# Column tiles of TensorE in a chunked recurrence: 32-token blocks for five levels, compact scores, state and norms from PSUM

### What does this kernel compute?

```python
def step(S, inputs):                      # per head, S is 64 x 64
    r_t, k_t, v_t, w_t = inputs
    kv = k_t[..., :, None] * v_t[..., None, :]
    out_t = einsum('bhn,bhnm->bhm', r_t, u * kv + S)
    S = kv + w_t[..., :, None] * S
    return (S, out_t)
_, outs = jax.lax.scan(step, S0, (rh, kh, vh, wh))
out = (out - mean) * rsqrt(var + EPS) * ln_gamma + ln_beta    # per head
x = x + (out * g) @ W_o.T
x = x + (layernorm(x) @ sum(factors)) / sqrt(8) + bias
```

### What was edited?

Levels 0 to 4 compute, of each channel block, only the four 32 x 32 blocks of scores on the diagonal, each as a product with 32 weight columns and 32 moving columns into its own 32 partitions of one PSUM bank. Their scores are merged in a compact tile `near` (32 scores for each head and token), the bonus term is put on its diagonal, and ScalarE spreads it into `at`. Level 5, level 6, k times v, the bonus sums and scores times v are cut in column tiles too. VectorE takes over the bonus product, the step of the state (one operation that decays and adds, for each head) and the scaling of the norm, read from PSUM; GpSimd keeps only the scaling of k. The order on all engines is set anew. The core of the diff:

```diff
-                    for b in range(GB * g, GB * g + GB):
-                        mm = pe.matmul(bank_pair(l)[g][:, (b % GB) * P:(b % GB + 1) * P],
-                                       kb[:, parity, b, :], rbd[:, (l + parity) % 2, b, :], start=True, stop=True)
-                    mm.then_inc(a_done.sem, 1)
+                for b in range(CB):
+                    x, odd = divmod(b, 2)
+                    if l < LOW:                                      # LOW = 5, QUAD = 32
+                        for q in range(P // QUAD):
+                            rows = slice(QUAD * q, QUAD * q + QUAD)
+                            mm = pe.matmul(bank[rows, QUAD * b:QUAD * b + QUAD], kb[:, parity, b, rows],
+                                           placed[:, b, :, QUAD // 2 * q:QUAD // 2 * q + QUAD // 2],
+                                           start=True, stop=True)
+                    elif l == 5:
+                        for k in range(2):
+                            low = QUAD * (2 * k + odd)
+                            mm = pe.matmul(bank[low:low + QUAD, HALF * x:HALF * x + HALF],
+                                           kb[:, parity, b, HALF * k:HALF * k + QUAD],
+                                           placed[:, b, :, QUAD * k:QUAD * k + QUAD], start=True, stop=True)
+                    else:
+                        mm = pe.matmul(bank[HALF * odd:HALF * odd + HALF, P * x:P * x + P], kb[:, parity, b, :HALF],
+                                       placed[:, b], start=True, stop=True)
+                mm.then_inc(a_done.sem, 1)
...
-                for b in range(CB):
-                    mm = pe.matmul(ps_s[:, 2 * b:2 * b + 2], rk[:, b, :], bonus[:, b, :], start=True, stop=True)
+                for half in range(2):
+                    for j in range(GB):
+                        b = GB * half + j
+                        mm = pe.matmul(ps_a[SUMS][QUAD * j:QUAD * j + QUAD, :CHUNK], bonus[:, b, :], rk[:, b, :],
+                                       start=half == 0, stop=half == 1)
...
-                for b in range(GB * n, GB * n + GB):
-                    cols = slice(b * P, b * P + P)
-                    mm = pe.matmul(ps_s[:, (b % GB) * P:(b % GB + 1) * P], kt[:, cols], vb[:, parity, cols],
-                                   start=True, stop=True)
+                for b in range(CB):
+                    for j in range(2):
+                        cols = slice(P * b + HEAD * j, P * b + HEAD * j + HEAD)
+                        mm = pe.matmul(ps_s[HEAD * j:HEAD * j + HEAD, HEAD * b:HEAD * b + HEAD], kt[:, cols],
+                                       vb[:, parity, cols], start=True, stop=True)
...
-                        mm = pe.matmul(ps_o[n][:, at_col + HEAD * j:at_col + HEAD * j + HEAD],
-                                       at[:, parity, head, :], vb[:, parity, head * HEAD:(head + 1) * HEAD],
-                                       start=False, stop=j == 1)
+                        for c in range(0, P, QUAD):
+                            mm = pe.matmul(ps_o[n][c:c + QUAD, at_col + HEAD * j:at_col + HEAD * j + HEAD],
+                                           at[:, parity, head, c:c + QUAD],
+                                           vb[:, parity, head * HEAD:(head + 1) * HEAD], start=False, stop=j == 1)
...
-                dst = halves(at[:, parity, H // 2 * g:H // 2 * (g + 1), :], l)[:, :, :, 1, :]
-                src = bank_pair(l)[g][:].rearrange("p (h j q) -> p h j q", h=H // 2, j=n)
+                dst = near[:].rearrange("p h (n u s) -> p h n u s", u=2, s=1 << l)[:, :, :, 1, :]
+                src = level_bank(l)[:, :H * QUAD // 2].rearrange("p (h n s) -> p h n s", h=H, s=1 << l)
                 dve.copy_predicated(dst, msk.to_broadcast(dst.shape), src).then_inc(cp_done.sem, 1)
...
+                for b in range(CB):
+                    for j in range(2):
+                        rows = slice(HEAD * j, HEAD * j + HEAD)
+                        added = dve.scalar_tensor_tensor(
+                            state[rows, parity, b, rows], state[rows, 1 - parity, b, rows],
+                            decay_view(1 - parity, LEVELS)[rows, b, :], ps_s[rows, HEAD * b:HEAD * b + HEAD],
+                            ALU.mult, ALU.add)
+                added.then_inc(s_added.sem, 1)
...
+                for q in range(P // QUAD):
+                    rows = slice(QUAD * q, QUAD * q + QUAD)
+                    spread = act.copy(at[rows, parity, :, rows], near[rows, :, :])
...
+            PORTIONS = {0: (0, range(12)), 2: (0, range(12, 24)), 4: (1, range(8)), 5: (1, range(8, 16)),
+                        6: (1, range(16, 24))}
+
             def body(i, pair, parity):
+                if has(i):
+                    bonus_sums(i)
                 for l in range(LEVELS):
                     if has(i):
                         level(i, pair, parity, l)
-                    if has(i, 1):
-                        if l in (0, 2):
-                            state_part(i, 1 - parity, l // 2)
-                        if l < 4:
-                            outputs(i, 1 - parity, l)
-                    if l in (4, 5) and has(i, 2):
-                        turn_norm(i, l - 4)
-                    if l == 5 and has(i):
-                        bonus_sums(i)
-                    if l != 3 and has(i, 4):
-                        project(i, parity, l // 4, range(CB * (l % 4), CB * (l % 4) + CB))
+                    if l == 1 and has(i):
+                        turn_sums(i)
+                    if l == 1 and has(i, 1):
+                        state_part(i, 1 - parity)
+                        outputs(i, 1 - parity, 0)
+                        outputs(i, 1 - parity, 1)
+                    if l in (2, 3) and has(i, 1):
+                        outputs(i, 1 - parity, l)
+                    if l == 3 and has(i, 2):
+                        turn_norm(i, 0)
+                        turn_norm(i, 1)
+                    if l in PORTIONS and has(i, 4):
+                        project(i, parity, *PORTIONS[l])
                 if has(i):
                     turn_k(i, parity)
```

More of the change, by code:

```diff
@@ L891, in recurrence_phase @@
         GB = CB // 2
+        QUAD = 32
+        LOW = 5
         ident = sb("ident", [P, P])
-        masks = sb("masks", [P, LEVELS, HALF], I32)
-        bonus = sb("bonus", [P, CB, 2])
+        masks = sb("masks", [P, LOW + 2, QUAD // 2], I32)
+        bonus = sb("bonus", [P, CB, QUAD])
         gam, bet = sb("gam", [P, CB]), sb("bet", [P, CB])
@@ L915, in recurrence_phase @@
         split_load, split_high, split_low, w_low = load_split(nc, ctx, phase, [(w_o, wo_hi, wo_lo)], SLOTS=2)
-        ps_a = [[ps(f"a{s}{g}", [P, 512]) for g in range(2)] for s in range(2)]
+        ps_a = [ps(f"a{n}", [P, 512]) for n in range(4)]
         ps_o = [ps(f"o{n}", [P, 512]) for n in range(2)]
@@ L1066, in body @@
                                  ).then_inc(stored.sem, 16)
+                if has(i, -1):
+                    sp.wait_ge(o_done.sem, o_done.now(i - 1))
+                    sp.wait_ge(s_done.sem, s_done.now(i - 1))
+                    load_rv(i, parity, 1)
                 if has(i, 2):
@@ L1085, in _, with scale_k @@
         def _(pool):
[L1086 to L1087 removed]
+            k_done.grant(pool)
             pool.memset(at[:], 0.0).then_inc(zeroed, 1)
[L1090 to L1102, removed]
+            def scale_k(i, parity, l):
+                pool.wait_ge(a_done.sem, a_done.now(i, l))
                 if l == 0:
@@ L1106, in scale_k @@
                     pool.wait_ge(p_done.sem, p_done.now(i, l - 1))
[L1107 to L1110, removed]
+                    pool.wait_ge(k_done.sem, k_done.now(i, l - 1))
+                left = halves(kb[:, parity], l)[:, :, :, 0, :]
+                right_decay = decay_view(parity, l)[:, :, 1::2]
@@ L1137, in _ @@
-            products(0, 0, 0, 0)
-            def body(i, pair, parity):
[L1140 to L1150, removed]
+            def body(i, pair, parity):
+                for l in range(LEVELS if has(i) else 0):
+                    scale_k(i, parity, l)
@@ L1155, in _ @@
         def _(dve):
-            for s in (p_done, cp_done, r_done, o_read, gn, s_added, y_done, ylo_done, x1_done):
+            for s in (p_done, cp_done, diag_done, r_done, rk_done, gn, n_done, s_added, y_done, ylo_done, x1_done):
                 s.grant(dve)
-            for tile in (rbd, state, bonus):
+            for tile in (rbd, state, bonus, near):
                 dve.memset(tile[:], 0.0).then_inc(zeroed, 1)
-            dve.memset(dsb[:], 0.0).then_inc(zeroed, 1)
-            dve.wait_ge(consts, 16 * 6)
-            dve.wait_ge(zeroed, 5)
+            dve.wait_ge(consts, N_CONSTS)
+            dve.wait_ge(zeroed, N_ZEROED)
             def block_decays(i, pair, parity, of):
@@ L1211, in outputs, with copy_diagonal @@
-            def outputs(i, parity, n):
-                own = dvo[:, 1 - parity, 512 * n:512 * n + 512]
```

(180 more changed lines are left out.)

242 lines of the change are left out of this document (110 added, 132 removed).

### What did one profiled run look like?

One profiled execution on the slowest core, in us unless ns is written; L12 is line 12 of the kernel. 1 busy time (PEld: TensorE's weight loads), 2 busy tenths in 40 slices (PEclk: granted clock), 3 DMA queues, 4 the chain that ended last, 5 costly groups with the idle time before them and its releaser, 6 DMA issues. The chain is left out here.

```text
span 3646.2 us, 53430 instructions
## 1 busy us (share of the span) xinstructions
PE 3368.1 (92%) x17216; PEld 2694.7 (74%) x17216; DVE 2045.8 (56%) x2706; ACT 1212.7 (33%) x2069; POOL 1323.7 (36%) x1037
## 2 busy tenths in 40 slices
PE   6998689999999999979997899999999999969999
PEld 2222278888888888758886788888888888848887
DVE  6764354465556555455542877677676767533332
ACT  3554322222222222222221554444445444422221
POOL 1110143444444444324431654554555455302211
PEclk9998599999999999989998899999999999989999
DMA  6543353354335433333322332223332223232221
GB/s 201 165 145 104 117 167 122 122 163 134 123 122 158 138 121 121 119 112 121 122 94 93 105 105 93 98 98 104 98 103 93 92 97 98 76 110 92 83 90 69
DMA packets 332674, 418.30 MB, mean 115 GB/s; under 512 B 32632, under 2 KB 198008, under 8 KB 332568
## 3 DMA queue, kind: packets, MB, share of 16 engines
q1 hardware_dynamic: 332568, 416.97, 35.5%
HBM read 270.61 MB, written 144.71 MB: 114 GB/s over the span
## 5 line engine op out<-in xcount | busy, mean ns | idle before, releaser
L694 POOL TENSOR_TENSOR p_xx<-p_h 128x512 f32<-128x512 f32 x256 | 392.0, 1532 | 1045.0 <-DVE p_prod L746 875.6
L855 PE MATMUL p_out<-p_hi,p_whi 128*128 128x512 f32 x1536 | 603.8, 393 | 5.3 <-DVE p_wlo L733 5.3
L855 PE MATMUL p_out<-p_lo,p_whi 128*128 128x512 f32 x1536 | 604.3, 393 | 0.0
L855 PE MATMUL p_out<-p_hi,p_wlo 128*128 128x512 f32 x1536 | 603.6, 393 | 0.0
L746 DVE SCALAR_TENSOR_TENSOR p_prod<-p_mix,p_maa,p_xx 128x512 f32<-128x512 f32 x256 | 192.1, 750 | 630.9 <-issue 464.5
L1413 PE MATMUL r_a<-r_rbd,r_kb 128*128 128x128 f32 x3584 | 447.0, 278 | 29.5 <-ACT r_rbd L1311 25.3
L1413 PEld LDWEIGHTS r_a<-r_rbd,r_kb 128*128 128x128 f32 x3584 | 436.9, 194 | 45.3 <-issue 24.6
L1111 POOL TENSOR_TENSOR r_kb<-r_kb,r_decays 128x256 f32<-128x256 f32 x384 | 276.5, 723 | 520.8 <-PE r_a L1413 503.9
L807 ACT ACTIVATE p_stage<-p_out 128x512 f32<-128x512 f32 x256 | 153.2, 598 | 775.7 <-PE p_out L855 775.7
L738 DVE TENSOR_TENSOR p_lo<-p_xf,p_hi 128x512 fp32r<-128x512 f32 x256 | 365.0, 1434 | 0.2
L855 PEld LDWEIGHTS p_out<-p_hi,p_whi 128*128 128x128 f32 x1536 | 291.3, 190 | 69.3 <-issue 5.8
(11 more groups left out here) (130 smaller groups left out, 5782.5 us busy)
## 6 DMA issues: line engine op xcount, KB each, us to landing
p_h<-hT SPq DMA_DIRECT2D x256, 256.5 KB, 2.9
p_factor<-in_factors SPq DMA_DIRECT2D x128, 256.0 KB, 2.9
n_x<-in_hidden SPq DMA_DIRECT2D x32, 512.0 KB, 6.3
hT<-n_h SPq DMA_DIRECT2D x64, 256.0 KB, 2.9
wT<-n_stage SPq DMA_DIRECT2D x64, 256.0 KB, 2.0
kT<-p_stage SPq DMA_DIRECT2D x64, 256.0 KB, 2.1
rT<-p_stage SPq DMA_DIRECT2D x64, 256.0 KB, 2.1
gT<-p_stage SPq DMA_DIRECT2D x64, 256.0 KB, 2.1
```

Source lines behind the costliest of these rows:

```text
L694: pool.tensor_tensor(xx[:, b % 2, :], h[:, b, 0:WIN], h[:, b, 1:WIN + 1], ALU.subtract).then_inc(xx_ready.sem, 1)
L855: mm = pe.matmul(ps_out[n % 4][:], left, right, start=b == 0 and xs is hi and ws is w_hi, stop=b == CB - 1 and xs is lo)
```

### How long did it take before?

| what | value |
|---|---|
| median of 3 runs | 3648.7 us (3648.35 to 3651.58) |
| profiled execution, its own time | 3647.96 us |
| its span | 3646.2 us |
| PE busy over the span | 3368.1 us (92%) |
| DVE, ACT, POOL busy over the span | 2045.8, 1212.7, 1323.7 us (56%, 33%, 36%) |
| window 2300 to 2700 us, 400 us of the recurrence: PE busy | 376.49 us |
| same window: DVE, ACT, POOL busy | 288.93, 185.82, 204.49 us |
| same window: mean granted TensorE clock | 0.97 of full speed |

### Faster or slower?

Change in run time: +2.6%.

The changed kernel takes 3744.85 us (3743.32 to 3755.49, 4 runs) against 3648.52 us of the kernel before in the same runs. The ratio is 1.0259, 95% interval 1.0246 to 1.0272: slower by 96 us.

A forecast was written before the change was run, and what follows sets the result against it. The prediction took TensorE to bound the recurrence. Some 7.5 us saved in a chunk against 3 us of new waits gave net 4.5 us times 32 chunks, about 145 us: 3505 us, range 3390 to 3700.

The forecast's parts named there:

- What bounds the kernel before: Recurrence: TensorE sets the time, 35 us busy of 37.3 us a chunk, paced by weight loads rather than moving columns.
- the 1.95 us of a level's sixteen matmuls: Low levels before: sixteen full-width matmuls of 128 moving columns take 1.95 us, about 0.122 us each.
- The work saved on TensorE, 5.75 us in a chunk: TensorE, per chunk: five low levels save 1.75 us, levels 5 and 6 2 us, bonus and k times v 2 us.
- narrow matmuls were put at 25 ns: Low levels: narrow matmuls in different columns overlap at about 25 ns each, so a level takes 1.6 us instead of 1.95.
- The strongest rival: TensorE: narrow matmuls don't overlap, 42 ns each, outputs' 65; levels add 3.7 us, outputs 4.5; near 3840 us; slower 0.26.
- The wait of 2.1 us for the projection's bank: TensorE, each chunk: the 2.1 us wait for the projection's bank should go with the new order.
- 3 us of new waits on the scaling of k: Each chunk: 3 us of new waits because the scaling of k is no longer done in halves.
- The cost that the forecast set at nothing: TensorE: added instructions, a low level 16 to 64 matmuls, outputs 48 to 144, counted only through the matmuls' pace.

### Why was the prediction wrong?

It forecast 3505 us, 145 us saved; the kernel took 3745 us, 96 us more than before. What it said of TensorE's work held: narrow matmuls in different columns do overlap, and the work got less. The sum failed in its term for new waits, and had no term for a loop that is more than twice as long.

- **What bounds the kernel before:** right. TensorE had 376 of 400 us busy. One reading was a little high: the 1.95 us of a level's sixteen matmuls hold the whole length of the last; from start to start a level took 1.78 us, 0.111 us a matmul and not 0.122.
- **The work saved on TensorE, 5.75 us in a chunk:** its busy time fell from 35.4 to 30.4 us, 5 us less. That this is close is in part luck. The narrow matmuls were put at 25 ns and took 10.8 (64 in 0.69 us), and a low level fell from 1.78 to 0.69 us. But the outputs got slower, a quarter from 1.26 to 1.56 us, and the granted clock fell from 0.97 to 0.89. The strongest rival, that narrow matmuls don't overlap and the kernel gets slower by that, did not happen; the time came out slower by another way.
- **The wait of 2.1 us for the projection's bank, which should go:** it fell to 1.0 us (9.3 us in 10 times).
- **"3 us of new waits on the scaling of k":** this is the step that failed. TensorE was idle for 10.9 us of each chunk, where the forecast came to 3 (2.1 us gone, 3 us new). It waits for GpSimd's scaling hardly at all. It waits for ScalarE, 2.4 us in a chunk at level 6 and 2.2 at level 5, because ScalarE's next operation in order waits 7.6 us for VectorE's gate, and the gate stands behind the sixteen operations of the state (4.68 us). The forecast looked at how much work VectorE had (27 us before, about 23.5 after) and took it as free; its place in the order was the cost. With the state's step moved later on VectorE, and nothing else, the kernel took 3632.16 us, 113 us less.
- **The cost that the forecast set at nothing:** it counted the added instructions (16 to 64 in a low level, 48 to 144 in the outputs) and priced only their pace. The loop over two chunks grew from 1,136 to 2,565 instructions of TensorE. In the loop before no instructions were transferred from memory, in the changed one 12 blocks of 16,384 bytes in each turn. At each of the 11 jumps back TensorE stops for 4.4 us (48.7 us in all) 28 instructions behind the loop's first one until the next block lands, and then runs for some 6 us at a granted clock of 0.53. With the recurrence written out without a loop the kernel took 3656.19 us, 89 us less.
- **What the stop depends on:** where the loop begins. Moved by 64 instructions the same loop lost it and took 3675.93 us. A loop shorter by 15%, with scores times v in wide products, ran at 3656.25 us, got the stops back when its first instruction was moved to the old place, and took 3744.83 us, 16 us of which are the added waits at the start. The Trainium skill, page Runtime: NRT & Kernel Launch, section Instruction fetch mechanics, says that an engine's instructions are refilled in blocks of 256 and that a taken branch to one that isn't there waits for a transfer. The traces agree: the branch back took 3.3 to 3.7 us in the changed kernel and 0.2 in the one before. They show one thing more: counted in such blocks, the jump landed 28 instructions ahead of a boundary in the kernels that stopped and 220 ahead in those that didn't, so the costly wait was for the block behind the one that was jumped to.

**The main cause** of the measured 96 us is that TensorE, with less to do, came to wait: for the chain of ScalarE and VectorE (113 us came back when the state's step was moved) and for instructions at the loop's jump (89 us came back without the loop). Each of the two alone is nearly as large as the whole loss or larger. With both taken away the kernel took 3556.83 us, 188 us less than the changed one and 2.5% faster than the kernel before; that is still 52 us above the forecast. Per pair of chunks: 75.1 us before, 82.4 changed, 74.4 without the loop, 75.4 with the state's step later, 68.3 with both.

What stays open: in the run with both edits TensorE still waits 2.0 us in each chunk for VectorE's product of r and k, ahead of the bonus sums, and 2.0 us for ScalarE's placing at level 6; which order would end them wasn't tried. In the 6 us around the stop shown above the DMA engines were 82% busy with the chunk's own data, and no run shows whether that makes the block of instructions late.

### What carries over to other kernels?

When a change takes work from the bounding engine, ask which engine's order decides next, and walk it operation by operation: an engine that is 40% idle can hold the critical path when its operations wait in turns. A long burst of small operations belongs behind whatever another engine waits for. When a loop's program for one engine grows or moves, look at how long the branch back takes, whether the DMA view has transfers of instructions inside the loop, and whether the first operations after the jump wait for what the profile calls "issue"; compare with the loop written out or shifted by a few dozen instructions before the change itself is blamed. Read the price of such a stop from many turns, not from one.

### What did the runs show of the hardware?

- Narrow fp32 matmuls (32 weight columns, 32 moving columns) in four column groups followed one another every 10.8 ns, one for 64 weight columns every 34 ns (32 in 1.08 us), one of full width every 111 ns.
- Going between full width and 32 columns cost more than the outputs gained: two full products between narrow ones took 0.42 us from start to next start, where among wide ones in the kernel before they took 0.22 to 0.28; the 16 narrow ones took 0.36 us where 4 wide ones took 0.36 to 0.40. The Trainium skill, page TensorEngine Tiling (Array Packing), section Tiling Modes, says that a change of mode drains TensorE; the 0.14 to 0.20 us agree with it, but no run here shows the drain by itself.
- An idle time of 4.5 us on TensorE was followed by 6 us at a granted clock of 0.53, in which a projection matmul came every 0.43 us instead of 0.23. Shorter waits were followed by the same pace: in the run without a loop TensorE waited 3.0 us for level 6, and the projection behind it came every 0.43 us.
- A loop of 1,136 instructions of TensorE ran without any transfer of instructions, and its branch back took 0.2 us. Loops of 2,181 and 2,565 had 10 to 12 transfers of 16,384 bytes in a turn, and the branch back took 3.3 to 4.8 us, wherever the loop began. Where the loop began 28 instructions ahead of a boundary, TensorE then stopped for another 4.4 us.
- A VectorE operation on only 64 x 64 elements took 0.29 us each in a row of sixteen, 4.68 us for the step of the state; the gate, one operation on 128 x 1024, took 1.22 us.
